# A decoder layer's start-up order of its own, query norms by 32 columns of ones, and the last two products of the block inverse issued tile by tile

### Which function is being tuned?

```python
mixed = jax.nn.silu(conv)            # causal, 4 taps, of hidden_states @ W_qkv.T
q = _l2norm(q) * DK ** (-0.5)        # 16 key heads of 128, 32 value heads
k = _l2norm(k)
g = -jnp.exp(A_log) * jax.nn.softplus(a + dt_bias)
beta = jax.nn.sigmoid(b)
def step(state, inp):
    qt, kt, vt, gt, bt = inp
    state = state * jnp.exp(gt)[..., None, None]
    kv = jnp.einsum('bhk,bhkv->bhv', kt, state)
    delta = (vt - kv) * bt[..., None]
    state = state + jnp.einsum('bhk,bhv->bhkv', kt, delta)
    out = jnp.einsum('bhk,bhkv->bhv', qt, state)
    return (state, out)
...
var = jnp.mean(jnp.square(o), axis=-1, keepdims=True)
o = o * jax.lax.rsqrt(var + EPS) * norm_w
o = o * jax.nn.silu(z.reshape(Bn, Sn, HV, DV))
return o.reshape(Bn, Sn, VAL_DIM) @ W_out.T
```

### What does the change do?

- At steps below 0 every engine follows a table of its own, `RAMP`, with its own leads, and the gate computations (decays, betas) become pieces in it. `LEAD` goes from 9 to 14, `TAIL` from 1 to 4. `ORDER` is another order with other leads, in the attention and in the cross attention and FFN.
- For the first 7 steps keys and queries are projected into the banks that the solve does not use yet, alternating between two.
- The sums of squared queries: before, four products with the squares as weights and one column of ones; after, four products with 32 columns of ones as weights, each into 32 partitions of its own, a ScalarE copy and one transpose.
- `z6` of step n and `upd6` of step n-1 are issued alternately, tile by tile; they use disjoint quadrants of the array. `merged` is split into `merged`, `turned_in`, `joined`. After the last step one `upd6` is left (`last`).
- The coupling and readout factors are loaded through ScalarE's DMA queue, and the initial loads have another order.

```diff
-LEAD = 9
-TAIL = 1
+LEAD = 14
+TAIL = 4
...
+    EARLY = 7
+
+    def kq_dst(n, tile):
+
+        return (bank_b if tile else bank_a)[n % 2] if n < EARLY else kq_bank
...
+    RAMP = {
+        "pe": [(output, "o", 0, -2), (solve, "u", 0, -5), (solve, "u", 1, -5), (kq, "proj", 1, 9), (solve, "last", 0, -5),
+               (vz, "z", 1, 1), (solve, "z5", 0, 1), (gates, "turn", 0, 10), (output, "o", 1, -2), (solve, "pair", 0, -11),
...
     ORDER = {
-        "pe": [(solve, "z5", 0, 1), (vz, "v", 0, 2), (solve, "upd5", 0, 1), (kq, "proj", 1, 9), (output, "ot", 0, 0),
-               (solve, "z6", 0, 1), (vz, "z", 1, 2), (solve, "upd6", 0, 1), (output, "ot", 1, 0), (vz, "v", 1, 2),
-               (kq, "qq", 0, 9), (kq, "gram", 0, 9), (output, "oo", 0, 0), (output, "oo", 1, 0), (vz, "turn", 0, 2),
...
+        "pe": [(solve, "last", 0, -1), (solve, "upd5", 0, 0), (vz, "v", 1, 0), (output, "ot", 1, -2), (solve, "pair", 0, 0),
+               (kq, "qq", 0, 8), (kq, "gram", 0, 8), (output, "oo", 0, -2), (vz, "turn", 0, 0), (output, "oo", 1, -2),
+               (solve, "u", 0, -1), (kq, "turn", 0, 8), (vz, "turn", 1, 0), (solve, "u", 1, -1), (kq, "proj", 0, 9),
...
-                    sp_.wait_ge(o_done[h], n - 1)
...
-            sp_.dma_start(coup_in[:, par, :, :].rearrange("p u c -> p (u c)"), coup_d[n]).then_inc(s_loaded[par], 16)
-            sp_.dma_start(read_in[:, par, :, :].rearrange("p u c -> p (u c)"), read_d[n]).then_inc(r_loaded[par], 16)
...
-            if tile == 0:
-                if not first(n):
-                    pe.wait_ge(qeps_ready, n)
-            else:
+            if n < PER_G and tile == 0:
+                pe.wait_ge(x_split, n + 1)
+            if n > EARLY and tile == 0:
+                pe.wait_ge(qeps_ready, n)
+            if n >= EARLY and tile == 1:
                 pe.wait_ge(kq_conv, n * 2 + 1)
+            if 2 <= n < EARLY:
+                if tile == 0:
+                    pe.wait_ge(kq_conv, n * 2 - 3)
+                else:
+                    pe.wait_ge(qeps_ready, n - 1)
...
             for b in range(TB):
-                last = mm(kq_bank[:, b:b + 1], q_square[:, b * P:(b + 1) * P], ones[:, 0:1], start=True, stop=True)
-            last.then_inc(kq_proj, 1)
+                last = mm(kq_dst(n, 1)[BLK * b:BLK * b + BLK, 0:P], ones[:, :], q_square[:, b * P:(b + 1) * P],
+                          start=True, stop=True, tile_position=(0, BLK * b))
+            last.then_inc(q_summed, 1)
+
+        def turn_q(g, t, arg):
+            n = g * PER_G + t
+            pe.wait_ge(q_rows, n + 1)
+            nc.tensor.transpose(kq_dst(n, 1)[:, P:2 * P], q_square[:, 0:P], ident[:, 0:P]).then_inc(q_summed, 1)
...
+        def join(of, u):
+            return mm(bank_a[1][0:H, u * H:(u + 1) * H], z6[H:P, u, :], inv_r[H:P, of, u, H:P],
+                      start=True, stop=True, tile_position=(H, 0))
+
+        def pair(g, t, arg):
+
+
             n, par = g * PER_G + t, t % 2
-            pe.wait_ge(merged, n * 4 + 1)
+
+            pe.wait_ge(turned_in, n + 1)
+            if n > 0:
+                pe.wait_ge(z6_copied, n)
+                pe.wait_ge(merged, n * 2)
+            if not first(n - 1):
+                pe.wait_ge(joined, n - 1)
             for u in range(8):
+                if n > 0:
+                    upper = join(1 - par, u)
                 last = mm(bank_a[0][H:P, u * H:(u + 1) * H], coup_in[0:H, par, u, H:P], inv_t[0:H, par, u, :],
                           start=True, stop=True, tile_position=(0, H))
+            if n > 0:
+                upper.then_inc(upd6_done, 1)
             last.then_inc(z6_done, 1)
...
+        def rows_q(g, t, arg):
+            n = g * PER_G + t
+            act.wait_ge(q_summed, n * 2 + 1)
+            A(q_square[:, 0:P], kq_dst(n, 1)[:, 0:P], ACT.Copy).then_inc(q_rows, 1)
...
+        def prefetch(g, t, arg):
+            n, par = g * PER_G + t, t % 2
+            act.wait_ge(spilled, (n + 1) * SPILLS)
+            if not first(n - 1):
+                act.wait_ge(z6_done, n - 1)
+            act.dma_start(coup_in[:, par, :, :].rearrange("p u c -> p (u c)"), coup_d[n]).then_inc(s_loaded[par], 16)
...
             for s in range(-LEAD - 4, NSTEP + TAIL + 2 * B):
-                for part, piece, arg, lead in STEPS[name]:
-                    if 0 <= s + lead < NSTEP:
-                        step[part, piece]((s + lead) // PER_G, (s + lead) % PER_G, arg)
+                for part, piece, arg, lead in (RAMP if s < 0 else STEPS)[name]:
+                    for n in range(written[part, piece, arg], min(s + lead + 1, 1 if part == "gates" else NSTEP)):
+                        step[part, piece](n // PER_G, n % PER_G, arg)
+                        written[part, piece, arg] = n + 1
```

More of the change, by code:

```diff
@@ L343, in pool_program @@
             split_kq(tile, tile)
+        for t in range(PER_G):
+            cols_t = slice(t * 512, (t + 1) * 512)
+            pool.wait_ge(x_rounded, t + 1)
+            TT(x_lo[:, :, cols_t], x_cols[:, :, cols_t], x_hi[:, :, cols_t].bitcast(F32),
+               ALU.subtract).then_inc(x_split, 1)
         pool.wait_ge(vz_loaded, 16)
@@ L413, in pe_program, with turn_decay @@
         mm = nc.tensor.matmul
-        pe.wait_ge(loaded, 16 * N_LOADS)
-        pe.wait_ge(consts, 5)
-        pe.wait_ge(xT_loaded, 16)
+        pe.wait_ge(xT_loaded, 32)
         for b in range(B):
             for k in range(KD):
-                last = mm(bank[b // 8][:, (b % 8) * 64:(b % 8) * 64 + 64], x_cols[:, k, b * P:(b + 1) * P],
+                last = mm(bank[b // 8 + 2][:, (b % 8) * 64:(b % 8) * 64 + 64], x_cols[:, k, b * P:(b + 1) * P],
                           wab[:, k, :], start=(k == 0), stop=(k == KD - 1))
         last.then_inc(gates_mm, 1)
[L424 to L429, removed]
+        def turn_decay(g, t, arg):
+            pe.wait_ge(loaded, 16 * N_LOADS)
+            pe.wait_ge(dec_turns, 1)
+            for r in range(4):
+                last = nc.tensor.transpose(bank[1][:, r * P:(r + 1) * P], decay[:, r * P:(r + 1) * P], ident[:, 0:P])
+            last.then_inc(gates_mm, 1)
         def project(dst, hi, lo, tile, t):
@@ L612, in kq_piece, with decays, copy_decay @@
+        def decays(g, t, arg):
+            act.wait_ge(gates_v, 6)
+            for w in range(2):
+                last = A(decay.rearrange("p (g b w) -> p b g w", g=HK, w=2)[:, :, :, w],
+                         gsc.rearrange("p b (g w) -> p b g w", w=2)[:, :, :, w], ACT.Exp, scale=-1.0)
+            last.then_inc(dec_turns, 1)
+        def copy_decay(g, t, arg):
+            act.wait_ge(gates_mm, 2)
+            A(dec_rows, bank[1][:, :], ACT.Copy).then_inc(dec_turns, 1)
         def kq_piece(g, t, tile):
@@ L694, in round_gated, with readout @@
               ).then_inc(gated_rounded[h], 1)
+        def prefetch(g, t, arg):
+            n, par = g * PER_G + t, t % 2
+            act.wait_ge(spilled, (n + 1) * SPILLS)
+            if not first(n - 1):
+                act.wait_ge(z6_done, n - 1)
+            act.dma_start(coup_in[:, par, :, :].rearrange("p u c -> p (u c)"), coup_d[n]).then_inc(s_loaded[par], 16)
+        def readout(g, t, arg):
+            n, par = g * PER_G + t, t % 2
+            act.wait_ge(spilled, (n + 1) * SPILLS)
+            if not first(n - 1):
+                for h in range(2):
+                    act.wait_ge(o_done[h], n - 1)
+            act.dma_start(read_in[:, par, :, :].rearrange("p u c -> p (u c)"), read_d[n]).then_inc(r_loaded[par], 16)
         def block_turn(g, t, arg):
@@ L701, in block_turn @@
                 A(blk_t[:, :, :], blk[:, :, :].rearrange("p a c -> p c a"), ACT.Copy).then_inc(t_done, 1)
-        return {(kq, "tap"): kq_piece, (kq, "silu"): kq_act, (kq, "square"): square_q, (vz, "z"): z_piece,
+        return {(gates, "exp"): exponentials, (gates, "decay"): decays, (gates, "copy"): copy_decay,
+                (solve, "prefetch"): prefetch, (solve, "readout"): readout, (kq, "tap"): kq_piece, (kq, "silu"): kq_act, (kq, "square"): square_q, (kq, "rows"): rows_q, (vz, "z"): z_piece,
                           (vz, "tap"): v_piece, (vz, "silu"): v_act, (vz, "scale"): turn, (solve, "z5"): z5_piece,
@@ L730, in dve_program, with read_gates @@
-        dve.wait_ge(gates_v, 6)
-        V.tensor_tensor(gsc, gsc, nea.unsqueeze(1).broadcast_to([P, B, 32]), ALU.mult).then_inc(gates_v, 1)
-        dve.wait_ge(dec_rows_copied, 1)
-        V.memset(dec_rows.rearrange("p (r i) -> p r i", r=4)[:, :, 0:1], 0.0).then_inc(dec_rows_copied, 1)
-        dve.wait_ge(taps_loaded, 16)
+        def read_gates(g, t, arg):
+            dve.wait_ge(gates_mm, 1)
+            dve.wait_ge(loaded, 16 * N_LOADS)
+            for half in range(2):
+                src = bank[half + 2][:, :].rearrange("p (b h) -> p b h", b=8)
+                V.tensor_tensor(gx[:, half * 8:half * 8 + 8, :], src[:, :, 0:32],
+                                dtb.unsqueeze(1).broadcast_to([P, 8, 32]), ALU.add)
```

(28 more changed lines are left out.)

297 lines of the change are left out of this document (158 added, 139 removed).

### What did one profiled run look like?

The page is one execution under the profiler, slowest core; times in us unless marked ns, Lnnn a source line. Parts: engine busy times, 40 slices in busy tenths (PEclk is TensorE's granted clock), DMA queues, the critical chain, the costliest instruction groups (busy, mean ns, idle before and its releaser), DMA issues.

```text
span 2316.0 us, 50778 instructions
## 1 busy us (share of the span) xinstructions
PE 2054.4 (89%) x18648; PEld 1679.8 (73%) x18662; DVE 1726.7 (75%) x3985; ACT 1451.4 (63%) x3791; POOL 1197.3 (52%) x1828
## 2 busy tenths in 40 slices
PE   4447999999999999999999999999999789999995
PEld 3345878888887878888888888878777655566652
DVE  2657878888887878788887888888643468788863
ACT  2113766666666766576666766666666457788864
POOL 3043857667584857667585766658472312223221
PEclk9667999999999999999999999999999878899976
DMA  4225354544534354444534363544424200000000
GB/s 136 93 73 166 118 167 120 165 137 148 157 123 141 114 174 126 151 129 152 159 125 143 117 192 115 157 150 130 123 78 119 85 5 3 2 5 10 7 9 16
DMA packets 264087, 251.21 MB, mean 108 GB/s; under 512 B 201984, under 2 KB 209552, under 8 KB 263328
## 3 DMA queue, kind: packets, MB, share of 16 engines
q1 hardware_dynamic: 263840, 247.97, 34.5%
HBM read 153.23 MB, written 94.67 MB: 107 GB/s over the span
## 4 chain that ended last, share of the span: by engine, by line
PE 56%; DVE 14%; DMA 7%; ACT 7%; issue 6%; SPq 5%; POOL 5%; DVEq 0%; POOLq 0%; ACTq 0%
PE bank L435 13%; PE bank L581 5%; DMA t_blocks<-blk_t 5%; PE bank L552 4%; DVE gamma L768 3%; DVE conv_v L745 3%; PE bank L561 3%; PE bank L1185 3%; PE bank L540 2%; PE bank L531 2%; PE bank L1222 2%; DMA coup_in<-coup_spill 2%; PE bank L464 2%; PE bank L1263 2%; DVE conv_kq L745 2%
## 5 line engine op out<-in xcount | busy, mean ns | idle before, releaser
L745 DVE SCALAR_TENSOR_TENSOR conv_v<-bank,taps,conv_v 128x508 f32<-128x508 f32 (+2 forms) x384 | 284.0, 739 | 151.7 <-ACT conv_v L641 144.9
L381 POOL TENSOR_TENSOR blk<-blk,outer 128x30 f32<-128x30 f32 (+14 forms) x480 | 326.7, 681 | 37.6
L745 DVE SCALAR_TENSOR_TENSOR conv_kq<-bank,taps,conv_kq 128x508 f32<-128x508 f32 (+2 forms) x384 | 284.4, 741 | 73.1 <-ACT conv_kq L615 66.1
L378 POOL TENSOR_TENSOR outer<-blk 128x30 f32<-128x30 f32 (+14 forms) x480 | 237.5, 495 | 27.0
L386 POOL TENSOR_TENSOR orstd<-ovar,minus_half 128x4 f32<-128x4 f32 x128 | 127.4, 1009 | 209.6 <-DVE ovar L849 209.5
L653 ACT ACTIVATE vals<-bank,knorm 128x128 f32<-128x128 f32 x512 | 146.0, 368 | 133.0 <-PE bank L494 131.8
L405 POOL TENSOR_TENSOR gated_lo<-gated,gated_hi 128x512 fp32r<-128x512 f32 x128 | 162.2, 1280 | 124.9 <-ACT gated_hi L693 124.9
L1495 DVE TENSOR_REDUCE x_nmax<-bank 128x2 f32<-128x512 f32 x256 | 170.7, 684 | 60.9 <-PE bank L1222 58.3
L646 ACT ACTIVATE vT<-conv_v 128x512 f32<-128x512 f32 x128 | 80.7, 630 | 194.2 <-DVE conv_v L745 194.1
L435 PE MATMUL bank<-x_hi,vz_hi 128*128 128x512 f32 x512 | 190.7, 454 | 6.6 <-DVE conv_v L745 2.0
L820 DVE SCALAR_TENSOR_TENSOR coup_out<-bank,ncc,gamma 128x128 f32<-128x128 f32 x512 | 175.1, 342 | 1.8 <-DVE ncc L807 1.7
(11 more groups left out here) (193 smaller groups left out, 5758.9 us busy)
## 6 DMA issues: line engine op xcount, KB each, us to landing
decay_b<-decay_rows SPq DMA_DIRECT2D x64, 512.0 KB, 4.8
coup_spill<-coup_out SPq DMA_DIRECT2D x64, 512.0 KB, 3.4
read_spill<-read_out SPq DMA_DIRECT2D x64, 512.0 KB, 4.6
coup_in<-coup_spill SPq DMA_DIRECT2D x64, 512.0 KB, 3.9
read_in<-read_spill SPq DMA_DIRECT2D x64, 512.0 KB, 4.7
head_vz<-in_w_vz SPq DMA_DIRECT2D x16, 512.0 KB, 3.9
w_blocks<-coup_out SPq DMA_DIRECT2D x256, 32.0 KB, 2.0
blk<-w_blocks SPq DMA_DIRECT2D x16, 512.0 KB, 3.7
```

What stands on the lines that cost most here:

```text
L378: TT(part, blk[:, 0:r, r:r + 1].broadcast_to([P, r, wide]), blk[:, r:r + 1, r + 1:BLK].broadcast_to([P, r, wide]), ALU.mult).then_inc(e_st ...
L381: TT(blk[:, 0:r, r + 1:BLK], blk[:, 0:r, r + 1:BLK], part, ALU.add).then_inc(e_step, 1)
L745: return STT(acc[:, :, d:P], cur[:, :, 0:P - d], tap[:, 3 - d:4 - d], acc[:, :, d:P], ALU.mult, ALU.add)
```

### How fast was the old version?

| | before |
|---|---|
| time, median of 3 | 2314.63 us (2313.05 to 2325.88) |
| profiled execution: time, span | 2317.81 us, 2316.0 us |
| mean granted TensorE clock | 0.924 |
| busy PE, DVE, ACT, POOL | 2054.4, 1726.7, 1451.4, 1197.3 us |
| chain that ended last | PE 56%, DVE 14%, DMA 7%, ACT 7%, issue 6%, SP queue 5%, POOL 5% |

### What did the forecast say?

The prediction took TensorE to bound the steady part. From 2314.6 us it took 71 for the steady steps (1.5 x 64 = 96, less 25 for new waits) and 65 for the ramp: 2179, predicted as 2180, range 2115 to 2250.

### Faster or slower?

The edit saved 4.5% of the run time.

| | before | changed |
|---|---|---|
| time, median of 4 | 2320.26 us (2313.05 to 2336.81) | 2216.64 us (2212.12 to 2226.16) |
| ratio, 95% interval | | 0.9549 (0.9484 to 0.9614) |
| profiled execution: span | 2316.0 us | 2212.2 us |
| mean granted TensorE clock | 0.924 | 0.946 |
| busy PE, DVE, ACT, POOL | 2054.4, 1726.7, 1451.4, 1197.3 us | 1938.7, 1738.2, 1480.1, 1181.0 us |

The account below looks back on a forecast made before the run.

Parts of the forecast that it names:

- 83 us of TensorE's savings: Steady part, 64 steps: the gains counted for the 64x64 pair, 1.2 us per step, and the query norms, 0.1.
- the ramp: Start-up: alternating banks bring key steps from 21.5 us near VectorE's 13, about 60 us; first projection some 8 earlier; 65 summed.
- the coupling factors: Steady part: their loads leave the queue behind the inverse blocks, whose wait is 0.6 us per step; 0.2 counted as gain.
- In the steady part TensorE sets the end: Between 700 and 1300 us: TensorE, busy 569.9 of 600 us, limits the 26.1 us step; VectorE needs 21.4.
- the pair: Steady part, two 64x64-tile products: overlap takes 2.3 us to 1.2 and idle time goes; 1.2 us per step counted.
- the norms: Steady part, query norms costing 0.98 us per step: four 128-column products and a transpose replace them; 0.1 counted as gain.
- the tail: After 1850 us: only its order changes, counted as 0.
- The other side: No 64x64 overlap, ScalarE copy and DMA issues stall 2 us per step, tail loses 70: about 2330 us; slower 0.03.

### Why the prediction held, and where its sum was wrong

The forecast was 2180 us with 2115 to 2250, faster with 0.93. The kernel took 2216.6 us, 104 us less than the 2320.3 measured beside it, where 135 had been forecast. The direction and the range held; the parts of the sum did not. That the total fell into the range is partly luck: 83 us of TensorE's savings that mostly weren't there were made up by a stall at the end of each group of four steps, of which the forecast had priced only a small part.

**Main cause.** Of the 104 us gained in the profiled executions, 86.5 come from the 64 steps between the first and the last addition of output, 31.7 from the ramp, and 14.4 were lost behind it. The steady part repeats every four steps, and GpSimd's elimination hands over its blocks once in that time. A group of four took 103.25 us and now takes 97.3. Three of its steps hardly changed (24.5, 24.8 and 25.4 us before, 24.2, 24.6 and 25.4 now); the one behind the hand-over went from 28.5 to 23.1, which is 5.4 of the 5.9 us. There TensorE had stood still for the coupling factors, loaded behind the inverse blocks in the same queue, for 1.6 to 3.1 us, and its granted clock had then fallen to 0.5 (1.2 GHz) for 3 to 10 us, twelve times and 71.7 us between 300 and 1500 us.

Waits and drops differ from group to group, and a straight line through thirteen groups of the kernel before prices them (24.0 us, plus 0.93 of the wait, plus 0.42 of the time at 0.5, right to 0.1 us in each). By that estimate 2.1 us of the step were the wait and 2.5 the lower clock. The changed kernel has neither, and its clock stays at 1.0 there. The last 1.0 us, from 24.1 to 23.1, is TensorE's saved work: with both savings undone in the changed kernel (the two 64x64 products in separate blocks, the query norms in their old form) this step took 24.1 us. With only the load of the coupling factors moved to ScalarE's queue in the kernel before, it took 2279 us against 2323 (23 to 55 us less), a group 101.1 us, and nine of the twelve drops of the clock were gone. The Trainium skill says under TensorE: Matmul & The Clock Gate, HAM oscillation — how this bites in real kernels, that a wait for a DMA repeated in every block of work throttles the clock anew each time. The traces agree in kind; the waits here, 2.3 us on average, are shorter than the 3 to 5 us of that section's example.

**The step that failed: "In the steady part TensorE sets the end".** It was read from a busy share of 570 in 600 us and a chain that ran along TensorE. With three of four norm products left out of the kernel before, 0.74 us of TensorE's work per step, a group of four took 103.1 us against 103.25 in its traced execution; TensorE waited 10.3 us in 600 for VectorE's additions instead. (The median of that run fell by 29 us; its trace, of the slowest execution, doesn't show where.) With both savings undone in the changed kernel, 1.0 us of TensorE's work more per step, three steps of four kept their length to 0.1 us and the fourth grew by 1.0; the time went from 2216.6 to 2230.4, within the spread. So the terms "1.2 us per step" for the pair and "0.1" for the norms were worth 0.24 together, some 15 us by the period, not 83. The mechanism was right: tiles in disjoint quadrants overlap, 32 records in 1.15 us where two products took 1.14 each. The Trainium skill states it under TensorEngine Tiling (Array Packing), Key Properties: different tiles can load weights and multiply in parallel. The trace agrees. Work on an in-order queue that is busy to 95% had been taken for the limit.

**Mis-sized: the coupling factors.** Counted at 0.2 us per step, 13 us in all. Only the 14.7 us of wait in 600 had been weighed, and not the clock behind it, which by the estimate above cost somewhat more. Alone in the kernel before, this part gave 2.15 us per group in the trace, 0.54 per step, and 44 us by the medians.

**Left out: the order at the group's end.** Before, SyncE's queue issued 4.5 us of loads and spills between the end of elimination and its store, and the store of the inverted blocks took 7.3 to 9.0 us to land; 21.6 to 23.1 us passed from the end of elimination to the next group's first product. After, the first store is issued at once, the second 2 us later, each lands in 2.6 us, and 12.7 us pass. With the coupling factors put back in SyncE's queue in the new order, the kernel took 2215.7 us, no more: the order has room for it. Either part alone nearly removes the wait for the factors, but with the queue alone the step behind the hand-over still took 26.3 us, not 23.1. That the order removes the rest is read from the traces and from what the other parts did when undone one by one; it was not tried alone.

**Mis-sized: the ramp, 65 us in the forecast's sum (its parts, 60 and 8, give 68), 31.7 measured.** The first projection started 6 us earlier (33.4 us against 39.6). Key steps then came every 15.0 to 16.1 us rather than 21.5 while their projections alternated between two banks, and the next three every 19.6 to 21.0, not the 13 worked out from VectorE's busy time. The first 32x32 product started 43 us earlier (172.9 against 215.9), but the first addition only 31.7, because in the new order a step takes 49.8 us from that product to its addition, not 38.5. The alternating banks are most of it: with one bank key steps came every 19.2 us, the first addition at 248.6 us, and the kernel took 2246.2.

**Left at 0: the tail.** The stretch behind the last addition, in whose order the forecast saw neither gain nor loss, lost 14.4 us. With the old table for cross attention and FFN the changed kernel took 2192.3 us, 24 less; in the traces that is 7.9 us behind the last addition and 6.0 before it, so 6.5 of the 14.4 have another cause, which no run shows.

**The other side** priced a stall of 2 us per step from the added ScalarE copy and the loads it issues. With the copy and the transpose taken out again the kernel took 2208.9 us, within the spread of the changed one, and a group took 0.5 us more, not less: no such stall.

**What stays open.** What sets the steady step of 24.3 us. TensorE is busy 93% of it and VectorE 89%. VectorE's work cut by 1.6 us per step shortened it by 0.25, TensorE's grown by 1.0 lengthened it by 0.24, each in other steps of the group: three steps answer to VectorE and not to TensorE, the one behind the hand-over the other way round. The chain that ended last goes in turns over VectorE, GpSimd's elimination and reciprocal roots, and TensorE's output products; no run isolates it. Also open is what makes the first three steps of a group 0.5 us shorter together, and which of the order's moves lets the hand-over come sooner.

### What carries over to other kernels?

Look at the period over which work repeats, not at the mean step: a stall once in four steps hides behind 95% busy time, and the granted clock shows it at once. Where the length of such a stall differs from period to period, one trace prices it. Before pricing work taken off a busy in-order engine, leave some of it out and see whether the period moves; a chain of waits follows such a queue even when another loop sets the pace. When a long order table is replaced whole, time its parts alone: here the table of the second part cost 14 us by the traces and 24 by the medians, which the first part had won.

### What did the runs show of the hardware?

- In the kernel before, each wait of 1.6 to 3.1 us at the end of a group, with TensorE busy before it, was followed by a granted clock of 0.5 for 3.4 to 10.2 us. The changed kernel kept 1.0 for 1362 us on end (164 to 1526 us), though it idled 7% of that time, from 200 us on in waits of which none was over 1.3 us; a wait of 1.7 us stood right before its end. The length of the last wait alone doesn't decide: the changed kernel also had one of 1.7 us at 171 us with no drop behind it, and in the kernel before with the factors moved to ScalarE's queue three drops followed waits of 1.2 us, while one of 2.3 us had none.
- At 0.5 of the clock, in a kernel whose TensorE is busy 95%, a step lost some 0.42 us for each us at the lower clock (estimate from thirteen groups of the kernel before).
- Products of 64x64 tiles in disjoint quadrants overlap even when they are issued as two blocks, where the blocks meet: 1.89 us for 32 records, against 1.15 in turns and 1.14 + 1.14 apart.
- The store of the inverted blocks (512 KB) took 7.3 to 9.0 us to land in the steady part of the kernel before and 2.6 to 2.7 in the changed kernel. In the kernel before, in the group whose elimination ended at 1021 us, 1 MB of spills, a load of 512 KB and another store of 512 KB had been issued in the 3.4 us ahead of it; in the changed kernel, at 928.5 us, of these only the other store. No run varies this alone.
